# Order of the loads of queries and keys and of the second store in an attention and expert kernel

### What does this kernel compute?

```python
def _L1_ffn_ref(x, W_qkv, b_qkv, W_gate, b_gate, W_experts, b_experts):
    qkv = (x @ W_qkv + b_qkv).reshape(B, S, 3, H, hd)
    q, k, v = (qkv[:, :, 0], qkv[:, :, 1], qkv[:, :, 2])
    attn = jnp.einsum('bqhd,bkhd->bhqk', q, k) / jnp.sqrt(jnp.asarray(hd, x.dtype))
    attn = jax.nn.softmax(attn, axis=-1)
    attn_out = jnp.einsum('bhqk,bkhd->bqhd', attn, v).reshape(B, S, D)
    gate = jax.nn.softmax(x @ W_gate + b_gate, axis=-1)
    top_g, top_i = jax.lax.top_k(gate, TOP_K)
    combine = jnp.sum(jax.nn.one_hot(top_i, E, dtype=x.dtype) * top_g[..., None], axis=2)
    expert_out = jnp.einsum('bsd,edf->bsef', x, W_experts) + b_experts
    moe_out = jnp.einsum('bsef,bse->bsf', expert_out, combine)
    return attn_out + moe_out

x = x + _L0_ffn_ref(_L0_cond_ref(x, ...), ...)
x = x + _L1_ffn_ref(_L1_cond_ref(x, ...), ...)
```

### What does the change do?

SyncE's program alone is changed. Both reads stand ahead of the second store, and the wait for the attention's end, which came with that store, no longer stands before them; each sequence's reads wait instead until the 16 scores of that sequence are done. The values, the transfers and their sizes stay.

```diff
-            def read_parts(k):
-                sp.wait_ge(scr_written, 64 * (k + 1))
-                for b in range(BT):
-                    for i, (dst, part) in enumerate(((qs, Q_PART), (ks, K_PART))):
-                        for c in range(8):
-                            sp.dma_start(dst[16 * c:16 * c + 16, :, b * S:(b + 1) * S],
-                                         scr[i, part[c], :, b * S:(b + 1) * S].rearrange("(h d) t -> d h t", d=HD))\
-                                .then_inc(qk_loaded[b], 16)
+            def read_parts(k, b):
+                if not (isinstance(k, int) and k == 0):
+
+                    sp.wait_ge(s_ready, (k - 1) * NH + (b + 1) * H)
+                    settle(sp, "sp")
+                for i, (dst, part) in enumerate(((qs, Q_PART), (ks, K_PART))):
+                    for c in range(8):
+                        sp.dma_start(dst[16 * c:16 * c + 16, :, b * S:(b + 1) * S],
+                                     scr[i, part[c], :, b * S:(b + 1) * S].rearrange("(h d) t -> d h t", d=HD))\
+                            .then_inc(qk_loaded[b], 16)
 
             languages(0)
             write_parts(0)
 
             sp.wait_ge(wex_ready, 1)
-            read_parts(0)
+            sp.wait_ge(scr_written, 64)
+            read_parts(0, 0)
+            read_parts(0, 1)
             with sp.Fori(1, STEPS) as k:
                 languages(k)
                 store(k - 1, 0)
                 write_parts(k)
+                sp.wait_ge(scr_written, 64 * (k + 1))
+                read_parts(k, 0)
+                read_parts(k, 1)
                 store(k - 1, 1)
-                read_parts(k)
             store(STEPS - 1, 0)
             store(STEPS - 1, 1)
```

### What does the profiler show before the change?

How to read it: one execution, slowest core, us unless ns; L and a number is a source line. 1 busy time by engine, 2 the same in 40 slices (tenths; PEclk the granted TensorE clock), 3 DMA queues, 4 the chain that set the end, 5 groups by cost and what they waited for, 6 DMA issues and landing times.

```text
span 1242.8 us, 18794 instructions
## 1 busy us (share of the span) xinstructions
PE 1059.9 (85%) x5587; PEld 730.1 (59%) x5587; DVE 706.5 (57%) x1601; ACT 517.0 (42%) x1084; POOL 165.3 (13%) x207
## 2 busy tenths in 40 slices
PE   6284799896998779897898959989699977989898
PEld 3273567564675556655575646756466555756554
DVE  6265765673646636564556736467365655566453
ACT  0132054541545126361446415552264604555266
POOL 1205111211013010130102100120101201000000
PEclk9586899997999979998899979989799888989899
DMA  4311841138101751029111390016710293101900
GB/s 120 107 27 51 138 57 20 60 89 109 24 18 55 121 62 26 17 81 136 25 22 47 92 117 21 22 55 104 80 26 17 68 134 37 26 9 51 144 1 18
DMA packets 124181, 75.55 MB, mean 61 GB/s; under 512 B 29941, under 2 KB 120881, under 8 KB 124097
## 3 DMA queue, kind: packets, MB, share of 16 engines
q1 hardware_dynamic: 119392, 63.75, 30.8%
q0 software_dynamic: 4704, 11.02, 2.9%
HBM read 57.95 MB, written 16.78 MB: 60 GB/s over the span
## 4 chain that ended last, share of the span: by engine, by line
PE 65%; issue 12%; DVE 11%; SPq 6%; DMA 5%; ACT 1%; DVEq 0%; POOL 0%; ACTq 0%; POOLq 0%
PE bank L566 54%; PE bank L715 7%; DMA ks<-qk_parts 4%; SPq L464 3%; PE bank L630 2%; DVE up L971 2%; PE bank L734 2%; DVE qf L1026 1%; SPq L389 1%; SPq L385 1%; DVE nm L1183 1%; DVE st L1143 1%; DVE acc L1070 0%; DMA bg_col<-in_L_ffn_b_gate 0%; ACT gel L790 0%
## 5 line engine op out<-in xcount | busy, mean ns | idle before, releaser
L817 ACT ACTIVATE prob<-bank,nm 128x256 f32<-128x256 f32 x512 | 214.4, 477 | 260.0 <-DVE nm L1183 259.8
L1183 DVE TENSOR_REDUCE nm<-bank 128x2 f32<-128x512 f32 x256 | 174.6, 687 | 185.9 <-PE bank L566 133.3
L566 PE MATMUL bank<-pts,val 128*32 128x256 f32 x1024 | 273.0, 390 | 0.0
L825 ACT ACTIVATE pts<-bank 128x512 f32<-128x512 f32 x256 | 153.7, 600 | 162.3 <-PE bank L715 160.1
L715 PE MATMUL bank<-ident,prob 128*128 128x128 f32 x1024 | 157.7, 278 | 0.0
L566 PEld LDWEIGHTS bank<-pts,val 128*32 128x32 f32 x1024 | 92.4, 110 | 99.6 <-issue 45.0
L566 PE MATMUL bank<-wex_h,act_h 128*128 128x512 f32 x256 | 117.4, 459 | 39.1 <-DVE acc L1077 39.1
L566 PE MATMUL bank<-ks,qs 128*128 128x256 bf16 x512 | 104.3, 290 | 44.3 <-DMA ks<-qk_parts 44.0
L715 PEld LDWEIGHTS bank<-ident,prob 128*128 128x128 f32 x1024 | 123.0, 144 | 6.5 <-issue 3.3
L566 PE MATMUL bank<-wex_l,act_h 128*128 128x512 f32 x256 | 110.8, 433 | 0.0
L566 PE MATMUL bank<-wex_h,act_l 128*128 128x512 f32 x256 | 109.4, 427 | 0.0
(11 more groups left out here) (189 smaller groups left out, 1627.5 us busy)
## 6 DMA issues: line engine op xcount, KB each, us to landing
qs<-qk_parts SPq DMA_DIRECT2D x128, 128.0 KB, 7.4
ks<-qk_parts SPq DMA_DIRECT2D x128, 128.0 KB, 8.8
qk_parts<-qk_parts_sb SPq DMA_DIRECT2D x32, 384.0 KB, 2.4
wraw<-in_L_cond_W SPq DMA_DIRECT2D x64, 64.0 KB, 2.1
out<-acc SPq DMA_DIRECT2D x16, 256.0 KB, 2.2
x<-in_x POOLq DMA_DIRECT2D x14, 256.0 KB, 3.2
wex_n<-in_L_ffn_W_experts SPq DMA_DIRECT2D x2, 1024.0 KB, 10.1
b_bc<-in_L_cond_b SPq DMA_DIRECT2D x16, 128.0 KB, 3.2
```

The source lines that it names most:

```text
L566: return pe.matmul(o, l, r, start=start, stop=stop)
L817: ins = nc.scalar.activation(prob[:, n % 2, qt], sc[n % 2][:, qt * S:(qt + 1) * S], ACT.Exp, bias=nm[:, n % 4, qt:qt + 1])
L825: nc.scalar.activation(pts[:, n % 2].rearrange("p a b -> p (a b)"), pt[n % 2][:], ACT.Copy)\
L1183: nc.vector.tensor_reduce(nm[:, n % 4], sc[n % 2][:].rearrange("p (q k) -> p q k", q=2), AX.X, ALU.max, negate=True).then_inc(nm_ready, 1)
```

### What were the times without the change?

| | |
|---|---|
| median of three runs | 1240.42 us |
| profiled execution, span | 1242.8 us |
| TensorE matmuls busy | 1059.9 us (85%) |
| VectorE busy | 706.5 us (57%) |
| ScalarE busy | 517.0 us (42%) |
| chain that ended last | PE 65%, issue 12%, DVE 11%, SPq 6%, DMA 5% |
| TensorE waits for `ks<-qk_parts` | 44.0 us, 8 times, at most 6.8 us |
| VectorE `nm` and `acc` L1077, idle put down to "issue" | 50.7 us and 43.9 us, 6 times each |
| issue to landing, median | write of parts 2.4 us, store 2.2 us, `qs` 7.4 us, `ks` 8.8 us |

### What did the forecast say?

TensorE's standstill for queries and keys (44.0 us over the run) was to shrink, but VectorE's wait for the late store to hold it up. With 3.4 us earlier loads, 6 lost, 2 returned: net loss 4, seven times, 28; 1268 us, between 1248 and 1292.

### Faster or slower?

The edit cost 2.5% of the run time.

The changed kernel takes 1271.96 us (median; 1269.67 to 1273.93) beside 1240.78 us for the kernel before on the same chip: a ratio of 1.0251, 95% interval 1.0207 to 1.0295, so 31 us slower. The profiled execution took 1269.67 us and its span is 1268.0 us. The profiled span before was 1242.8 us, so the two traces lie 25 us apart, less than the two medians.

What follows compares the result with a forecast made beforehand.

Steps and rivals of the forecast that it cites:

- the store issued near 439 and landing near 448: Second store, behind 32 load issues on SyncE's queue: issued near 439 us instead of 417.20, landing near 448.
- The earlier loads: Loads in each of seven loop steps: about 3.4 us earlier, alone taking 24 us in all from TensorE's waits.
- that idle: VectorE's unexplained idle under the loads, 7 to 9 us: should fall inside the new wait for the store.
- 4 us loss seven times: Net loss at the next step's first scores: 4 us in each of seven loop steps, 28 us in all.
- TensorE's late experts: TensorE's work from 436.06 to 442.5 us would come behind 448.4: about 6 us lost.
- The other side: Store lands soon after issue, at 441 to 442; 3.4 us largely kept, 1222 us; faster by over 1%: 0.10.
- The clock: Granted clock 0.63, then 0.77 after: less work in the slow stretch after one long wait, 2 us less lost.

### Why was the prediction right in its time, and which steps of it missed?

**Main cause, shown.** The second store was moved behind 32 loads on the same queue, and VectorE's adds that overwrite the second half of the accumulator wait for it: this made the kernel slower. The store was issued at 440.73 us and landed 8.24 us later, and VectorE stood 17.04 us in that step and 120.2 us over the run. With the store and its wait left out and all else as changed, the kernel took 1229.71 us instead of 1271.96. With the store moved only to the middle of the loads it took 1234.91 us and VectorE's wait was 17.1 us over the run. Where the prediction saw the store issued near 439 and landing near 448, the trace has 438.3 and 446.5 once its lag of 2.43 us is taken off (it reaches the same expert adds at 431.27 instead of 428.84 us).

**It is the order in the queue, more than full DMA engines.** In the step looked at, and without the 2.43 us of lag, the store landed 27 us later than in the kernel before: 21 us because it was issued later (438.3 instead of 417.2), 6 us because it landed more slowly. Issued by ScalarE on its own queue 3.1 us after the first load, the same store landed in 5.6 us among the same loads, and the kernel took 1235.7 us. On SyncE's queue it took 9.3 us behind 16 loads and 8.24 us behind 32. The Trainium skill says in "DMA: Bandwidth & Descriptors", section "Queues, rings and completion order", that SyncE and ScalarE each own one ring on each of the same 16 DMA engines, and that an engine takes turns between rings, packet by packet. The trace agrees: the store was served beside the loads, at 5.6 us instead of the 2.2 us of a quiet queue.

**The earlier loads were sized right, their worth was not.** The prediction gave 3.4 us earlier loads and a worth of 24 us if nothing else changed. They came 3.8 us earlier, and TensorE's wait for keys fell by 28 us. But with the early loads kept and the store left out, the kernel was 9 us faster than before (1229.71, ratio 0.989, interval 0.982 to 0.996), and 4 us with the store in the middle (0.992 to 0.998). This step missed. In the six turns of the loop TensorE's wait for keys was not what ended the stage. VectorE was: after its last expert adds it stood 7 to 9 us in front of the first maxima (`nm`), then 7 to 8 us more in front of the next expert add. So it was in the kernel before:

```profile
439.10 1.29 DVE L1183 TENSOR_REDUCE nm<-bank 128x2 f32<-128x512 f32 x2 [8.85 <-issue]
...
448.44 0.48 DVE L1077 SCALAR_TENSOR_TENSOR acc<-bank,cmb,acc 128x256 f32<-128x256 f32 x1 [7.66 <-issue]
```

With early loads and no second store both idles stayed, 8.56 and 6.94 us, though the scores were there 6 us ahead of the maxima. For the six turns that kernel's trace needs 1008.6 us, as before; with the store in the middle it is 1005.5 us and with the store on ScalarE's queue 1001.3 us, so at most 1.2 us a turn are gained.

**What that idle is.** The prediction called it unexplained. With the second store and half of the loads left out it fell from the 92.7 us of the kernel without that store to 6.8 us, and the time from 1229.71 to 1155.85 us, so it comes from the running transfers. What VectorE may be waiting for is suggested by the DMA view of the kernel without the second store, cut to the first of its two idles, 426.3 to 435 us (queue, packets, MB, share of 16 engines; above 100% packets overlap):

```profile
q1 hardware_dynamic: 2508, 1.21, 121.8%
q14 instruction: 2, 0.02, 1.3%
```

Two packets of the queue that brings instructions fall into it, beside 2,508 of the loads. In the changed kernel, where VectorE reaches the loop's turn at 449.8 us with the loads over, the idle is 2.42 us and an instruction packet is the only traffic:

```profile
q14 instruction: 1, 0.01, 1.2%
```

The Trainium skill says in "Runtime: NRT & Kernel Launch", section "Instruction fetch mechanics", that a taken branch whose target is not at hand forces a fetch by DMA before the engine can go on. The runs agree: the idle comes at the branch back and not where the loop is left. That the packets are VectorE's is inferred from their time and from this; the trace does not name their engine. Two more such packets fall into the second idle, which begins three VectorE instructions after the first; why it comes there is open.

**Not a 4 us loss seven times.** The prediction spread its 28 us evenly. The traces show two kinds of step. From the first expert adds at 152.44 to those of the last step at 1161.06 the kernel before needs 1008.6 us, the changed one 1023.0 us (152.32 to 1175.29): 14.4 us for six turns, 2.4 us each. From there to the end they need 81.7 us (of 1242.8) and 92.7 us (of 1268.0): 11 us in the last step alone. In a turn, most of the wait for the store replaces idle that VectorE had anyway. The prediction named this rightly for the first idle of 7 to 9 us, but the second went as well: near 430 us VectorE stood 8.85 and 7.66 us before, 16.5 us together, and 17.04 and 2.42 us after, 19.5 us together. TensorE's late experts resumed at 449.54 us, in the time of the kernel before 447.1, and not at 448.4 as forecast. After the last step the loop is left, and VectorE of the kernel before goes on at once when the keys are there:

```profile
1161.72 0.75 DVE L1046 TENSOR_TENSOR acc<-bank,x 128x256 f32<-128x256 f32 x2
1167.37 0.69 DVE L1183 TENSOR_REDUCE nm<-bank 128x2 f32<-128x512 f32 x1 [4.91 <-PE bank L566]
1169.93 0.48 DVE L1070 SCALAR_TENSOR_TENSOR acc<-bank,cmb,acc 128x256 f32<-128x256 f32 x1 [1.87 <-PE bank L566]
```

In the changed kernel TensorE stands there too, with nothing to hide it:

```profile
1177.53 0.39 PE L572 MATMUL bank<-ks,qs 128*128 128x256 bf16 x2 [1.72 <-DMA ks<-qk_parts]
1192.72 0.80 PE L572 MATMUL bank<-wex_h,act_h 128*128 128x512 f32 x1 [14.80 <-DVE acc L1052]
```

So a turn was over-sized (4 against 2.4 us) and the last step under-sized (4 against 11 us). The sum of 28 us came near the 25 us between the traces and the 31 us between the medians because the two errors, 10 us over and 7 us under, offset each other; that was luck. In this last step the earlier loads do pay: without the second store the part from there to the end takes 78.2 us (1158.64 to 1236.8), 3.5 us less than before.

**The other side.** The prediction's strongest rival was a store that gets through soon, with 1222 us. The store did not get through: it took 8.24 us in that step. Where other edits kept the store out of VectorE's way, the time was 1230 to 1236 us and not 1222, for VectorE's idle at the loop's turn takes most of the gain.

**The clock.** A part of the lost time was to come back, 2 us a step, as less work falls into the slow stretch. In the step looked at, the granted clock was 0.55 from 449.5 to 456 us and then 1.00; in the kernel before it was 0.63 from 436 to 449 and still 0.77 on average from 449 to 462. TensorE's busy time over the run fell from 1059.9 to 1044.9 us for the same 5,587 matmuls. 15 us over seven steps are 2.1 us each, which is the size forecast. It goes with TensorE's long wait for the store: the busy time is 1047.0 us with the loads held back and the store behind them, and 1061.1 us with the store left out. That all of it is the clock at this place is not shown.

### What carries over to other kernels?

A transfer put behind others in one queue is issued later and, here, landed only at their end, so before reordering ask which engine waits for what is pushed back: a store of 256 KB, whose landing frees a buffer, cost more than the loads gained. Put such a store in front of the half of the loads that nobody needs yet, or on another queue. Both took the loss away here, and neither was more than 4 us faster than the kernel before in the median. A wait that the profile names is worth only what the next unnamed one behind it leaves, and a change in a loop is to be priced apart for the turns and for the exit.

### What was not expected of the hardware?

VectorE pays 7 to 9 us in front of its first maxima after each turn of the loop, and 7 to 8 us once more a few instructions on, when the 16 DMA engines are full of loads, against 2.4 to 2.7 us once where they are idle. Over the run that is 94.6 us before the change (50.7 and 43.9), and leaving out half of the loop's loads took 74 us off the kernel without the second store. ScalarE's queue brought a 256 KB store through the same crowd in 4.6 to 6.0 us; on SyncE's queue it took 7.9 to 9.3 us behind 16 loads.
